# The sync queue issues the next tile's codes ahead of a tile's down codes and scales

## The chip, the cores and the metric

One core of one Trainium2 chip runs the whole kernel. The metric is the device time of one execution in microseconds; less is better. The engines are TensorE (PE, with its weight loads as PEld), VectorE (DVE), ScalarE (ACT), GpSimd (POOL) and SyncE (SP), which here only issues transfers.

## The reference

Two transformer layers on 2,048 tokens of width 512. The change touches only the second stage of the first layer, a feed-forward block whose weights are int4 codes with one scale for each group of 128 inputs:

```python
x = x + L0_attn(layernorm(x), wq, wk, wv, wo)
x = x + L0_ffn(layernorm(x), gate_q, gate_s, up_q, up_s, down_q, down_s)
x = x + L1_attn(layernorm(x), ...)     # power series branch and a dense swiglu branch
x = x + L1_ffn(layernorm(x), router_w, router_b, A, Bm)
# L0_ffn, H = 512, I = 1792, G = 128
Wg, Wu, Wd = dequant(gate_q, gate_s), dequant(up_q, up_s), dequant(down_q, down_s)
out = (silu(x @ Wg.T) * (x @ Wu.T)) @ Wd.T
```

## The kernel before

The kernel has two phases. The attention phase ends at about 533 us of the profiled span, and the token phase does all the rest. The first part of the token phase is the int4 feed-forward. Its 1,792 hidden channels are 14 tiles of 128, and the 2,048 tokens are four blocks of 512. Work goes in 56 units, each one tile for one block, in three rounds (`GROUPS0`): tiles 0 to 4, then 5 to 8, then 9 to 13. Within a round the order is block by block, so every tile of a round is first needed in the round's first four or five units, and then stays in the on-chip memory for the other three blocks. Tile i is first used in unit `FIRST0[i]`: 0 to 4 in the first round, 20 to 23 in the second, 36 to 40 in the third. Rounds therefore open with a burst of new weights and then run for 15 or so units without any.

Each tile needs three transfers, all issued by SP, each into a pair of buffers that tiles take in turn:

- `gate_up(i)` (line 724): the gate and up codes, 512 KB, into `RGI`.
- `down(i)` (line 728): the down codes, 256 KB, into `RDI`.
- the scale line (742): the down scales spread over the partitions, 256 KB, into `SC`.

ScalarE turns the codes into floats with `codes(i)` (line 859), which counts `s_q`. It does so in the middle of unit `FIRST0[i] - 1`, between its two calls of `leave`. VectorE multiplies down codes and scales in `down_scale(i)` (line 1072) in unit `FIRST0[i]`. One unit later ScalarE makes the high half, `down_high(i)` (line 866), and VectorE the low half, `down_low(i)` (line 1077), which counts `s_dl`.

A unit n has two halves, m = 2n (gate) and m = 2n + 1 (up). Each half is four partial products in PSUM banks 0 to 3, one for each group of 128 inputs, since each has its own scale. TensorE fills a bank with two matmuls (lines 1387 and 1389). ScalarE empties the first two banks of the half (`leave`, line 878) and VectorE the last two (`leave`, line 1050), which adds to what ScalarE wrote. A bank must be empty before TensorE can fill it for the next half. GpSimd adds the two sums (`total`, line 793) and makes the low half of the product (`low`, line 797). TensorE's down matmuls (lines 63 to 65) follow three units behind, and in most units of the early blocks a tile of tokens is normalised and transposed too (lines 846, 1267, 852, 1040).

SP executes its program in order, and a wait of SP holds back everything behind it. Before the change its loop is, for tile i: wait until `codes(i - 2)` has freed the `RGI` buffer, issue `gate_up(i)`, wait until `down_low(i - 2)` has freed the `SC` and `RDI` buffers, issue `down(i)` and the scales.

Of the kernel before, what the change touches and what calls it, by code (L numbers as in the profile page):

```python
# [21 lines left out]
P = 128  # L22
D = 512
# [8 lines left out]
F0 = 1792  # L32
# [601 lines left out]
class TokenPhase:  # L634
# [85 lines left out]
    def sync(self, sp):  # L720
        d = self.d

        def gate_up(i, src, n):
            sp.dma_start((self.RGI if src is d["gu0"] else self.RG)[:, n % 2, :], src[i // 2, i % 2]
                         ).then_inc(self.s_rg[n % 2], 16)

        def down(i, src, n):
            sp.dma_start((self.RDI if src is d["d0"] else self.RD)[:, n % 2, :],
                         src[i // 2][:, i % 2 * D:(i % 2 + 1) * D]).then_inc(self.s_rd[n % 2], 16)

        for i in range(F0 // P):
            if i >= 2:
                sp.wait_ge(self.s_q, i - 1)
            gate_up(i, d["gu0"], i)
            if i == 0:
                sp.dma_start(self.sgu[:, :], d["sgu0"]).then_inc(self.s_cst, 16)
                sp.dma_start(self.disc[:, :], d["disc"].to_broadcast([P, G])).then_inc(self.s_cst, 16)
                sp.dma_start(self.point[:, :], d["point"]).then_inc(self.s_cst, 16)
            if i >= 2:
                sp.wait_ge(self.s_dl, i - 1)  # L740
            down(i, d["d0"], i)
            sp.dma_start(self.SC[:, i % 2, :], d["sd0"][i // 2:i // 2 + 1, i % 2 * D:(i % 2 + 1) * D].to_broadcast([P, D])
                         ).then_inc(self.s_sc[i % 2], 16)
        sp.dma_start(self.RA[:, :, :], d["ra"]).then_inc(self.s_ecst, 16)
        sp.dma_start(self.rb[:, :], d["rb"].to_broadcast([P, E8])).then_inc(self.s_ecst, 16)
        sp.dma_start(self.iota[:, :], d["iota"]).then_inc(self.s_ecst, 16)
        sp.wait_ge(self.s_q, 13)
        sp.dma_start(self.RG[:, 0, :], d["ug"]).then_inc(self.s_rg[0], 16)
        sp.wait_ge(self.s_q, 14)
        gate_up(0, d["gu1"], 15)  # L750
        sp.wait_ge(self.s_dl, 13)
        sp.dma_start(self.SC[:, 0, :], d["bm"]).then_inc(self.s_sc[0], 16)
        for m in range(G + 1):
            if m < 2:
                sp.wait_ge(self.s_dl, 13 + m)
            else:
                sp.wait_ge(self.s_fl, m - 1)
            sp.dma_start(self.RD[:, m % 2, :], d["fuse"][m]).then_inc(self.s_rd[m % 2], 16)
        for i in range(F1 // P):
            if i == 1:  # L760
                sp.wait_ge(self.s_ugl, 1)
            if i >= 2:
                sp.wait_ge(self.s_gul, i - 1)
            if i >= 1:
                gate_up(i, d["gu1"], 15 + i)
            if i < 2:
                sp.wait_ge(self.s_fl, 6 + i)
            else:
                sp.wait_ge(self.s_el, i - 1)
            down(i, d["d1"], 21 + i)  # L770
        for j in range(0, NT, 2):
            sp.wait_ge(self.s_y, j + 2)
            sp.dma_start(self.out[j:j + 2].rearrange("a p n -> p a n"), self.X[:, j:j + 2, :]).then_inc(self.s_st, 16)
        sp.wait_ge(self.s_st, 16 * NT // 2)
# [811 lines left out]
```

## Time and profile before

| | us |
|---|---|
| median of three runs | 1438.09 |
| the runs | 1434.58 to 1438.46 |
| the profiled execution | 1435.56 |
| its span on the core | 1433.8 |
| TensorE busy in the span | 1341.1 (94%) |
| VectorE busy | 905.6 (63%) |
| ScalarE busy | 746.3 (52%) |
| GpSimd busy | 358.1 (25%) |
| ScalarE idle until gate and up codes landed | 17.2 in 5 waits |

The span is what the rows below are measured in: times in them count from its start. The execution as a whole took 1.8 us more than its span. Busy shares are means over stages that are limited by different things; the five waits in the last line all lie in the openings of the three rounds.

### The profile page before, as it was taken

To read this page: it belongs to the slowest core of one execution; us is meant where nothing else is said; L and a number is where in the kernel's file an instruction comes from. 1 tells how busy PE (TensorE), PEld (TensorE's weight loads), DVE (VectorE), ACT (ScalarE), POOL (GpSimd) and SP (SyncE) were. 2 spreads that over 40 slices of the span, in tenths; PEclk is the share of its full clock that TensorE was granted. 3 is DMA by queue.
4 is the path that set the end of the run, shared out by engine and by line. 5 is a ranking of instruction groups with operands and counts; after the bars stand their busy time and mean duration, and the time that the engine had idled before them with its cause. 6 is when DMAs were issued, how large, how long until landed. Compare 5 with 4: busy or idle time off the path is not lost.

```text
span 1433.8 us, 22302 instructions
## 1 busy us (share of the span) xinstructions
PE 1341.1 (94%) x8176; PEld 1110.6 (77%) x8176; DVE 905.6 (63%) x1641; ACT 746.3 (52%) x1512; POOL 358.1 (25%) x262
## 2 busy tenths in 40 slices
PE   4999999999999966899999999999999999999996
PEld 3788888888888744678778778777888888888885
DVE  6888888888888745776676677776532223223435
ACT  4776676776867727566655656643221121123333
POOL 4010100101000003566666666631011030120000
PEclk9999999999999988999999999999999999999998
DMA  3200000000000002300120130010010020000001
GB/s 143 98 1 1 1 0 0 0 0 0 0 0 0 1 20 85 103 1 1 45 74 0 45 104 9 9 52 23 0 45 22 1 65 2 9 15 0 30 30 59
DMA packets 15495, 39.24 MB, mean 27 GB/s; under 512 B 2240, under 2 KB 2624, under 8 KB 14912
## 3 DMA queue, kind: packets, MB, share of 16 engines
q1 hardware_dynamic: 15424, 38.30, 8.1%
q8 instruction: 44, 0.72, 0.2%
q14 instruction: 27, 0.22, 0.1%
HBM read 34.10 MB, written 4.19 MB: 27 GB/s over the span
## 4 chain that ended last, share of the span: by engine, by line
PE 49%; DVE 6%; ACT 2%; DMA 2%; issue 2%; POOL 1%; SPq 0%; DVEq 0%; ACTq 0%; POOLq 0%
PE PB L63 12%; PE PB L65 12%; PE PB L64 12%; PE PB L1387 6%; PE PB L1389 5%; DMA tRGI<-in_gu 1%; DVE tT L1050 1%; PE PB L1267 1%; DVE X L1067 1%; PE PB L1356 1%; ACT tT L878 1%; DVE tst L1024 1%; ACT tXN L846 1%; DVE tHL L1092 0%; DVE tDL L1077 0%
## 5 line engine op out<-in xcount | busy, mean ns | idle before, releaser
L1050 DVE SCALAR_TENSOR_TENSOR tT<-PB,tsgu,tT 128x512 f32<-128x512 f32 x224 | 157.7, 745 | 114.2 <-PE PB L1389 89.1
L793 POOL TENSOR_TENSOR tT<-tT 128x512 f32<-128x512 f32 x112 | 168.2, 1502 | 150.0 <-DVE tT L1050 150.0
L1387 PE MATMUL PB<-tXTH,tQ 128*128 128x512 f32 x448 | 178.9, 399 | 26.1 <-DVE tT L1050 19.2
L878 ACT ACTIVATE tT<-PB,tsgu 128x512 f32<-128x512 f32 x224 | 142.0, 686 | 112.6 <-PE PB L1389 102.1
L330 ACT ACTIVATE PR<-PB,nmx 128x128 f32<-128x128 f32 (+1 forms) x512 | 173.9, 429 | 35.3 <-DVE nmx L421 32.9
L1389 PE MATMUL PB<-tXTL,tQ 128*128 128x512 f32 x448 | 176.5, 394 | 0.0
L268 POOL TENSOR_TENSOR RA<-RA,RB 128x512 f32<-128x512 f32 x32 | 45.0, 1405 | 391.2 <-DVE RB L396 391.2
L1231 DVE TENSOR_TENSOR tHF<-PB,tSG 128x512 f32<-128x512 f32 x40 | 27.7, 692 | 180.8 <-PE PB L65 180.8
L421 DVE TENSOR_REDUCE nmx<-PB 128x2 f32<-128x512 f32 (+1 forms) x192 | 128.4, 684 | 17.1 <-PE PB L524 9.1
L1387 PEld LDWEIGHTS PB<-tXTH,tQ 128*128 128x128 f32 x448 | 84.9, 189 | 54.5 <-DVE tT L1050 26.8
L63 PE MATMUL PB<-tXTH,tGUH 128*128 128x512 f32 x320 | 125.2, 391 | 0.0
L65 PE MATMUL PB<-tXTH,tGUL 128*128 128x512 f32 x320 | 124.6, 389 | 0.0
L64 PE MATMUL PB<-tXTL,tGUH 128*128 128x512 f32 x320 | 124.5, 389 | 0.0
L541 PE MATMUL PB<-ident,PR 128*128 128x128 f32 x768 | 115.6, 276 | 4.1 <-ACT PR L330 2.8
L63 PE MATMUL PB<-WH,aXTH 128*128 128x256 f32 x384 | 114.7, 299 | 1.5 <-DVE aXTL L375 1.2
L64 PE MATMUL PB<-WL,aXTH 128*128 128x256 f32 x384 | 109.8, 286 | 0.0
L65 PE MATMUL PB<-WH,aXTL 128*128 128x256 f32 x384 | 109.7, 286 | 0.0
L1389 PEld LDWEIGHTS PB<-tXTL,tQ 128*128 128x128 f32 x448 | 84.9, 190 | 16.4
L541 PEld LDWEIGHTS PB<-ident,PR 128*128 128x128 f32 x768 | 85.8, 141 | 13.3 <-issue 7.0
L988 ACT ACTIVATE tSG<-PB 128x512 f32<-128x512 f32 x40 | 23.9, 598 | 133.9 <-PE PB L65 133.9
L427 DVE COPY PT<-PB 128x512 f32<-128x512 f32 x128 | 85.5, 684 | 11.8 <-PE PB L541 11.0
L63 PE MATMUL PB<-tDH,tHH 128*128 128x512 f32 x224 | 89.4, 399 | 0.0
(171 smaller groups left out, 3136.6 us busy)
## 6 DMA issues: line engine op xcount, KB each, us to landing
tRGI<-in_gu SPq DMA_DIRECT2D x14, 512.0 KB, 4.8
tRG<-in_gu SPq DMA_DIRECT2D x10, 512.0 KB, 3.5
X<-in_x SPq DMA_DIRECT2D x8, 512.0 KB, 3.4
out<-X SPq DMA_DIRECT2D x8, 512.0 KB, 2.8
tRDI<-in_d SPq DMA_DIRECT2D x14, 256.0 KB, 2.7
tSC<-in_sd SPq DMA_DIRECT2D x14, 256.0 KB, 4.3
X<-in_wqkvo SPq DMA_DIRECT2D x3, 1024.0 KB, 7.3
tRD<-in_d SPq DMA_DIRECT2D x10, 256.0 KB, 3.2
```

Source lines behind the costliest of these rows:

```text
L63: nc.tensor.matmul(out, lhs[0], rhs[0], start=first, stop=False)
L64: nc.tensor.matmul(out, lhs[0], rhs[1], start=False, stop=False)
L65: return nc.tensor.matmul(out, lhs[1], rhs[0], start=False, stop=last)
L330: ins = nc.scalar.activation(PR[:, j, h * w:(h + 1) * w], SC[j][:, h * w:(h + 1) * w], ACT.Exp, bias=nmx[:, j, h:h + 1])
L421: nc.vector.tensor_reduce(nmx[:, j, 0:heads], SC[j][:, :].rearrange("p (h n) -> p h n", h=heads), axis=AXX, op=ALU.max, negate=True).then_ ...
L427: nc.vector.tensor_copy(PT[:, u % 2, 2 * j - 2:2 * j, P:384], TP[n % 2][:, :].rearrange("p (h n) -> p h n", h=2)).then_inc(tp_free[n % 2], 1)
L541: ins = nc.tensor.transpose(TP[n % 2][:, c * P:(c + 1) * P], PR[:, j, c * P:(c + 1) * P], ident[:, :])
L793: nc.gpsimd.tensor_tensor(t[:, 0, :], t[:, 0, :], t[:, 1, :], ALU.add).then_inc(self.s_sum, 1)
L878: nc.scalar.activation(self.T[:, m % 4, p, :], PB[k][:, :], ACT.Identity, scale=self.sgu[:, c:c + 1]).then_inc(self.s_ta, 1)
L1050: nc.vector.scalar_tensor_tensor(t, PB[k][:, :], self.sgu[:, c:c + 1], t, ALU.mult, ALU.add).then_inc(self.s_tv, 1)
L1387: nc.tensor.matmul(PB[k][:, :], self.Q[i % 6][:, g, k, :], self.XTH[:, b, k, :], start=True, stop=False)
L1389: nc.tensor.matmul(PB[k][:, :], self.Q[i % 6][:, g, k, :], self.XTL[:, b, k, :], start=False, stop=True).then_inc(self.s_gu, 1)
```

## The change

SP's loop is shifted by one between the two kinds of transfer. In step i it now issues `gate_up(i)` and then the down codes and scales of tile i - 1, and it has one step more. The waits are the same for each transfer: `gate_up(i)` for `codes(i - 2)`, `down(i)` for `down_low(i - 2)`. Only what stands in front of what in SP's queue differs. Nothing else in the kernel is changed.

```diff
-        for i in range(F0 // P):
-            if i >= 2:
-                sp.wait_ge(self.s_q, i - 1)
-            gate_up(i, d["gu0"], i)
+        for i in range(F0 // P + 1):
+            if i < F0 // P:
+                if i >= 2:
+                    sp.wait_ge(self.s_q, i - 1)
+                gate_up(i, d["gu0"], i)
             if i == 0:
                 sp.dma_start(self.sgu[:, :], d["sgu0"]).then_inc(self.s_cst, 16)
                 sp.dma_start(self.disc[:, :], d["disc"].to_broadcast([P, G])).then_inc(self.s_cst, 16)
                 sp.dma_start(self.point[:, :], d["point"]).then_inc(self.s_cst, 16)
-            if i >= 2:
-                sp.wait_ge(self.s_dl, i - 1)
-            down(i, d["d0"], i)
-            sp.dma_start(self.SC[:, i % 2, :], d["sd0"][i // 2:i // 2 + 1, i % 2 * D:(i % 2 + 1) * D].to_broadcast([P, D])
-                         ).then_inc(self.s_sc[i % 2], 16)
+            if i >= 1:
+                if i >= 3:
+                    sp.wait_ge(self.s_dl, i - 2)
+                down(i - 1, d["d0"], i - 1)
+                sp.dma_start(self.SC[:, (i - 1) % 2, :], d["sd0"][(i - 1) // 2:(i + 1) // 2, (i - 1) % 2 * D:((i - 1) % 2 + 1) * D
+                                                                  ].to_broadcast([P, D])).then_inc(self.s_sc[(i - 1) % 2], 16)
```

## Rows read from the trace of the kernel before

**Rows 1.** The page, part 1: busy time, share, instructions.
```profile
PE 1341.1 (94%) x8176; PEld 1110.6 (77%) x8176; DVE 905.6 (63%) x1641; ACT 746.3 (52%) x1512; POOL 358.1 (25%) x262
```

**Rows 2.** Waits, 470 to 920 us: waiter, releaser, us in total, times, longest.
```profile
ACT tQ L859 <- DMA tRGI<-in_gu: 17.2, 5, 3.9
```

**Rows 3.** Timeline of ScalarE: start, duration, work, idle before it.
```profile
548.92 1.04 ACT L859 CAST tQ<-tRGI 128x1024 fp32r<-128x1024 int32 x1
...
562.96 0.62 ACT L866 CAST tDH<-tSC 128x512 fp32r<-128x512 f32 x1 [1.17 <-DVE tSC L1072]
567.44 1.04 ACT L859 CAST tQ<-tRGI 128x1024 fp32r<-128x1024 int32 x1 [3.87 <-DMA tRGI<-in_gu]
...
578.13 1.05 ACT L859 CAST tQ<-tRGI 128x1024 fp32r<-128x1024 int32 x1 [3.27 <-DMA tRGI<-in_gu]
...
695.87 1.05 ACT L859 CAST tQ<-tRGI 128x1024 fp32r<-128x1024 int32 x1
...
713.09 1.04 ACT L859 CAST tQ<-tRGI 128x1024 fp32r<-128x1024 int32 x1 [3.59 <-DMA tRGI<-in_gu]
...
820.64 1.05 ACT L859 CAST tQ<-tRGI 128x1024 fp32r<-128x1024 int32 x1 [3.22 <-DMA tRGI<-in_gu]
...
831.32 1.05 ACT L859 CAST tQ<-tRGI 128x1024 fp32r<-128x1024 int32 x1 [3.26 <-DMA tRGI<-in_gu]
```

**Rows 4.** Timeline of SP's queue, the same columns.
```profile
562.12 0.43 SPq L724 DMA_DIRECT2D tRGI<-in_gu  x1
...
708.02 0.43 SPq L724 DMA_DIRECT2D tRGI<-in_gu  x1
...
815.94 0.43 SPq L724 DMA_DIRECT2D tRGI<-in_gu  x1
...
835.46 1.85 SPq L742 DMA_DIRECT2D tSC<-in_sd  x1
```

**Rows 5.** The page, part 6: issues, KB each, median us to landing.
```profile
tRGI<-in_gu SPq DMA_DIRECT2D x14, 512.0 KB, 4.8
...
tSC<-in_sd SPq DMA_DIRECT2D x14, 256.0 KB, 4.3
```

**Rows 6.** Timeline of TensorE's matmuls.
```profile
564.30 0.50 PE L1387 MATMUL PB<-tXTH,tQ 128*128 128x512 f32 x1 [3.38 <-DVE tT L1050]
...
576.90 0.50 PE L1387 MATMUL PB<-tXTH,tQ 128*128 128x512 f32 x1 [2.60 <-DVE tT L1050]
...
714.87 0.47 PE L1387 MATMUL PB<-tXTH,tQ 128*128 128x512 f32 x1 [1.61 <-ACT tT L878]
...
721.77 0.54 PE L1387 MATMUL PB<-tXTH,tQ 128*128 128x512 f32 x1 [2.27 <-DVE tT L1050]
...
822.42 0.47 PE L1387 MATMUL PB<-tXTH,tQ 128*128 128x512 f32 x1 [1.25 <-ACT tT L878]
...
829.32 0.50 PE L1387 MATMUL PB<-tXTH,tQ 128*128 128x512 f32 x1 [2.28 <-DVE tT L1050]
...
833.10 0.47 PE L1387 MATMUL PB<-tXTH,tQ 128*128 128x512 f32 x1 [1.01 <-ACT tT L878]
```

**Rows 7.** Timeline of VectorE.
```profile
569.17 1.41 DVE L1050 SCALAR_TENSOR_TENSOR tT<-PB,tsgu,tT 128x512 f32<-128x512 f32 x2 [4.34 <-ACT tT L878]
...
714.83 1.41 DVE L1050 SCALAR_TENSOR_TENSOR tT<-PB,tsgu,tT 128x512 f32<-128x512 f32 x2 [4.06 <-ACT tT L878]
...
840.73 1.78 DVE L1072 TENSOR_TENSOR tSC<-tRDI,tSC 128x512 f32<-128x512 int32 x1
```

**Rows 8.** Windows, TensorE alone: stretch, length, busy (instructions), granted clock, DMA share, GB/s.
```profile
565.10:571.70 6.60, 4.91 (x14) 0.50 0.19 75
...
721.70:728.00 6.30, 6.22 (x20) 0.73 0.45 151
```

**Rows 9.** The page, part 5: ScalarE's `leave`, busy us, mean ns of one, idle before it.
```profile
L878 ACT ACTIVATE tT<-PB,tsgu 128x512 f32<-128x512 f32 x224 | 142.0, 686 | 112.6 <-PE PB L1389 102.1
```

**Rows 10.** Tile `tSC`: VectorE's products, duration ns min/median/max.
```profile
L1072 DVE TENSOR_TENSOR tSC<-tRDI,tSC x14: 681/1778/1786, 554.2 to 840.7; 128x512 f32<-128x512 int32 x14
```

## Prediction

> **What bounds the kernel.** I read the page first, for the share of each engine: TensorE is busy 94% of the span, nobody else over 63% [rows 1]. So a microsecond counts only if it ends as idle time of TensorE, or as time in which its clock was not at full speed. About 90 us of the span are such idle time. The second view is the list of waits over the int4 feed-forward, for what a transfer holds up: ScalarE stands 17.2 us in 5 waits for gate and up codes [rows 2]. That is the most this change can remove there, since it touches no other work. The third view is the timeline of each engine around those five waits, to see what of 17.2 us reaches TensorE.
>
> The five are tiles 3 and 4 in the opening of the first round (3.87 and 3.27 us), tile 8 in the second (3.59), tiles 12 and 13 in the third (3.22 and 3.26) [rows 3]. Each looks the same. SP issues the codes of tile i directly behind the down codes and scales of tile i - 1, which wait for `down_low(i - 3)`. For tile 3 that is 562.12, the transfer takes about 5 us, and ScalarE, which came to `codes(3)` near 563.5, starts at 567.44 [rows 3, 4]. But the buffer these codes go into was free far earlier: `codes(1)`, which frees it, ended at 549.96, 12 us before the issue [rows 3].
>
> **The change, transfer by transfer.** It adds no instruction and no byte: 14 codes, 14 down codes and 14 scales before and after. It swaps neighbours in one queue, and I take each new issue time from the waits that then stand in front.
>
> *Gate and up codes.* `gate_up(3)` no longer stands behind `down(2)`. It goes out when `codes(1)` ends, near 550.0, and lands by 555 with the 4.8 us median of such a transfer [rows 5]; ScalarE wants it at 563.5. `gate_up(4)` then stands behind `down(2)` and its scales, in the place that `gate_up(3)` had, 562.12 [rows 4], and lands by 567.4; ScalarE will want it near 572. `gate_up(8)` goes out when `codes(6)` ends, 696.9 [rows 3], where it went out at 708.02 [rows 4]; wanted at about 709.5. `gate_up(12)` does likewise, behind `codes(10)`, one round later. `gate_up(13)` takes the place that `gate_up(12)` had, 815.94 [rows 4], lands by 821, and is wanted near 825. The tightest of the five has 4 us to spare, so all five waits go. What they cost in TensorE's time is worked out below.
>
> *Down codes and scales.* They can now be held by a codes buffer. Within a round this costs nothing: `gate_up(i + 1)` waits for `codes(i - 1)`, done a unit and more before the `down_low(i - 2)` that `down(i)` waits for anyway. Tile 1's go out behind `gate_up(2)`, about 4 us later than before, and are needed some 16 us after that. Tiles 6 and 10 stand now behind the first codes of the next round, which wait for its first `codes`. They go out at the opening of the round and no longer at the end of the burst before, 90 and 66 us later, yet 16 us before their product is due. The cover is that distance; it would be gone if a transfer of 4.3 us [rows 5] took four times as long. The tightest distance is tile 13's: its scales were issued at 835.46 (an issue that itself took 1.85 us) and used at 840.73 [rows 4, 7], 5.3 us for a median landing of 4.3. Issue and use both move with the stage, the issue by more than the use, so I cost this at 0, with 0 to 1 us in the range. Who waits for a late `down(i)` is `down_scale`, behind it on VectorE the next `leave`, and then TensorE.
>
> *The start.* The first codes of tile 1 now stand ahead of tile 0's down codes and scales, but all of these follow the constants for which ScalarE waits first, so nothing ahead of them changes: 0, bounded by half a microsecond each way, about one issue of 0.43 us [rows 4].
>
> **From ScalarE's idle time to TensorE's.** ScalarE's next work after `codes` is `leave` of the unit's second half, so VectorE's `leave`, GpSimd's sum, and a bank of TensorE hang on it. I take the rounds one by one.
>
> *First round.* TensorE is limited by VectorE here and idles anyhow. Behind tile 3's wait, TensorE began the half at 564.30, when VectorE released a bank [rows 6]; that does not move. ScalarE, free at about 564.5, would empty the first bank at 564.8 and not at 568.4, but VectorE needs the third bank. Six matmuls from 564.30, those past 565.1 at the half clock of that stretch (0.50 granted [rows 8]; 0.43 us each and not 0.23), put it at 566.6, for 569.17 before [rows 7]: 2.6 us. The transposition behind the half's eighth matmul can go at 567.2; it went when ScalarE had released its bank, 0.69 us [rows 9] after 568.4, so at 569.1: 1.9 us. It leads to VectorE's next work, so this round's first term is between 1.9 us and, if the clock were full, 3.4; I take 2.1. Behind tile 4's wait, TensorE began its half at 576.90 [rows 6], so ScalarE's `leave`, which followed `codes(4)` at 579.1 [rows 3], could come at 577.4. VectorE's came 0.8 us behind it (as 569.17 behind 568.4), at 579.9, and could at 578.5; the transposition came 0.7 behind it, at 579.8, and could when TensorE's half is through, 578.8. That is 1.0 to 1.4, and I take 1.2. Round one: 3.3 us, from 2.9 to 4.8.
>
> *Second round.* Here TensorE has work of its own to go on with. Behind tile 8's wait it idled 1.61 us for ScalarE at 714.87, and then 2.27 us for VectorE at 721.77 [rows 6]. The second is the end of VectorE's chain that began at 714.83, 4.06 us idle [rows 7]: accumulation, low part, product, next `leave`. ScalarE gains its 3.59 less some 0.2 for which it would wait for TensorE anyway, the chain shifts by 3.4, and so does the matmul at 721.77. TensorE then arrives about 2 us sooner and still waits about 1. Behind 721.70 the granted clock was 0.73 over 6.3 us [rows 8], that is 0.27 x 6.3 = 1.7 us of work lost, after 4 us of idle time in the nine before. With only 1 us of it left, this likely goes as well; I put in two thirds, 1.1. Round two: 4.5, from 3.4 (the dip stays) to 5.1.
>
> *Third round.* The same first step: 1.25 us of idle at 822.42 goes, and the matmul at 829.32 comes 3.0 sooner [rows 6] (3.22 less 0.2). Then tile 13's wait, whose end TensorE awaited 1.01 us at 833.10 [rows 6]. ScalarE would be over 5 us sooner there, so TensorE is held by its own work alone: 3.0 + 1.0 = 4.0, and three short waits of 0.1 us behind it go, 4.2. No dip of the clock lies here. Round three: 4.2, from 3.5 to 4.6.
>
> Sum: 3.3 + 4.5 + 4.2 = 12.0 us of the 17.2. Behind each opening TensorE is nearly always busy, and every other engine's work there hangs on it, so nothing takes the gain back. From the profiled execution's own 1435.56 this gives 1423.6. That execution was 2.5 us under the median of the runs and within their spread, and from the median the sum would be 1426.1. I forecast 1425.0.
>
> **A cost that moves by itself.** VectorE's product of down codes and scales took 0.68 us at least and 1.78 at the median of 14 [rows 10]: 1.1 us more wherever GpSimd was at work on the same instant's data. The Trainium skill ("GPSIMD Engine Reference", Key points) says that GpSimd shares its on-chip memory interfaces with VectorE and contends with VectorE instructions of two such inputs, as this product is; the trace agrees. By that page the new timing could bring such meetings where none was. In terms of the rows: the chains above keep their order against GpSimd, because both hang on the same `leave`, so I leave this out of the sum; one meeting more or less in each round is 1.1 us each way, and it is the main reason why the range is wide.
>
> **The rivals.**
>
> *The wait is handed on (0.17).* The codes are there, but VectorE's chain (product, low part, statistics, each met by GpSimd) sets the next bank, and TensorE gains half: 1 us for each of tiles 3 and 4, 2.3 in round two, 2.6 in round three, 6.9 in all, and 1429. For it: in the first round TensorE waits for VectorE at 564.30 and 576.90 [rows 6] whatever the codes do. Against it: in the other rounds VectorE had stood idle 4 us for ScalarE [rows 7].
>
> *Nothing to be measured (0.06).* The transfers land no earlier in effect, or all of it goes into waits for VectorE: under 4.3 us, 1431.3 to 1438. Against it speak the 12 us between free buffer and issue.
>
> *All of it and more (0.08).* 17.2 us and both dips of the clock: 1418. Against it: tiles 3 and 4 wait in a stretch that VectorE limits.
>
> *Slower (0.03).* TensorE's clock. It fell to 0.50 for 6.6 us in round one and for part of a stretch in round two [rows 8], behind idle time of 3.38 and 2.27 us [rows 6], but not in round three behind a like 2.28. So where it falls depends on more than the idle time. A fall costs up to 0.50 x 6.6 = 3.3 us where TensorE has work. The change moves every idle gap that is left; there are about five, and if falls opened at four or more of them that had none, the 12 us would be eaten, with five 1440. Against it: the change takes idle time away and adds none. The Trainium skill ("TensorE: Matmul & The Clock Gate", Part 1) calls half speed the default that activity releases, which would speak for fewer falls; of where they come here only the rows tell.
>
> **Chances.** The forecast, 9 to 15 us gained, has 0.66; the rivals 0.17, 0.06, 0.08 and 0.03. About 0.3%, 4.3 us, is what a measurement of this kernel can tell from no change. Faster by more: 0.66 + 0.17 + 0.08 = 0.91; the same 0.06; slower 0.03. The range is from 1420, where the high ends of the three rounds (14.5) meet the lower base, to 1431, where the handed-on wait meets the higher base; it leaves out most of the second and third rivals and the slower one, under 2 in 10.
>
> **What the changed profile would show.** The waits of ScalarE for gate and up codes are gone or under 2 us in all. SP issues the codes of tile 3 near 550, of tile 8 about 11 us before the down codes of tile 7, and tile 10's down codes at the opening of round three. TensorE's idle time for ScalarE at 714.87, 822.42 and 833.10 has vanished, while that for VectorE behind it is 1 us. In the first round, TensorE's idle time ahead of the half at 564.30 still stands. VectorE never waits for down codes or scales. I would be wrong if VectorE's products of down codes waited for a transfer, if new clock falls stood in rounds two and three, or if the five waits were gone and TensorE's idle time was not less by some 10 us.

## The result and the profile after

| | before | changed |
|---|---|---|
| median of the runs, us | 1435.21 (5) | 1424.61 (5) |
| the runs | 1431.79 to 1438.46 | 1422.55 to 1425.64 |
| the profiled execution | 1435.56 | 1425.64 |
| its span | 1433.8 | 1423.9 |

The ratio is 0.9921, with a 95% interval of 0.9903 to 0.9938: 11.3 us less (8.9 to 13.9), where 12.0 were summed and 1425.0 was forecast. Among the changed kernel's five runs the profiled one was the slowest.

The page after, part 1, answers to [rows 1]: no engine has more or fewer instructions, the busy times are within 4 us of those before, and the share of TensorE is what it was in a span 9.9 us shorter.

```profile
PE 1341.8 (94%) x8176; PEld 1114.4 (78%) x8176; DVE 903.4 (63%) x1641; ACT 748.0 (53%) x1512; POOL 358.3 (25%) x262
```

Where the 9.9 us came from is read off SP's queue. In the changed kernel's timeline of that queue (start, duration, work), the first row opens the token phase, 690.17 is the first transfer of the second round and 793.31 that of the third:

```profile
533.25 0.34 SPq L724 DMA_DIRECT2D tRGI<-in_gu  x1
...
549.55 0.33 SPq L724 DMA_DIRECT2D tRGI<-in_gu  x1
563.56 0.33 SPq L728 DMA_DIRECT2D tRDI<-in_d  x1
...
564.40 0.43 SPq L724 DMA_DIRECT2D tRGI<-in_gu  x1
...
690.17 0.33 SPq L724 DMA_DIRECT2D tRGI<-in_gu  x1
...
696.52 0.33 SPq L724 DMA_DIRECT2D tRGI<-in_gu  x1
706.75 0.33 SPq L728 DMA_DIRECT2D tRDI<-in_d  x1
...
793.31 0.33 SPq L724 DMA_DIRECT2D tRGI<-in_gu  x1
793.68 0.43 SPq L728 DMA_DIRECT2D tRDI<-in_d  x1
```

The same three marks in the kernel before:

```profile
533.09 0.34 SPq L724 DMA_DIRECT2D tRGI<-in_gu  x1
...
690.59 0.33 SPq L724 DMA_DIRECT2D tRGI<-in_gu  x1
...
798.51 0.33 SPq L724 DMA_DIRECT2D tRGI<-in_gu  x1
```

The first mark is the start of the token phase, and each of the others is the moment when a round's first `codes` ends, so the stretch between two marks holds one round's opening. The first went from 157.50 to 156.92 us, the second from 107.92 to 103.14, and the rest of the span from 635.3 to 630.6. So the three rounds gave 0.6, 4.8 and 4.7 us (the token phase began 0.2 later). Forecast were 3.3, 4.5 and 4.2. The total is near, and the first round's part is not.

SP did what the order says. The codes of tile 3 went out at 549.55 (562.12 before, [rows 4]), those of tile 4 behind tile 2's down codes at 564.40, those of tile 8 at 696.52, 10 us ahead of tile 7's down codes, and tile 10's down codes at 793.68. In the list of waits ScalarE's for codes is gone altogether, and VectorE waits for no transfer.

TensorE after the change, in the openings of the rounds (start, duration of the first matmul behind a gap, the gap and what ended it), answers to [rows 6]:

```profile
555.80 0.79 PE L1389 MATMUL PB<-tXTH,tQ 128*128 128x512 f32 x1 [1.19 <-DVE tT L1052]
...
565.50 0.80 PE L1389 MATMUL PB<-tXTH,tQ 128*128 128x512 f32 x1 [2.54 <-DVE tT L1052]
...
576.19 0.80 PE L1389 MATMUL PB<-tXTH,tQ 128*128 128x512 f32 x1 [3.21 <-DVE tT L1052]
...
586.63 0.50 PE L1389 MATMUL PB<-tXTH,tQ 128*128 128x512 f32 x1 [0.49 <-DVE tT L1052]
...
718.01 0.50 PE L1389 MATMUL PB<-tXTH,tQ 128*128 128x512 f32 x1 [1.09 <-DVE tT L1052]
...
821.14 0.50 PE L1389 MATMUL PB<-tXTH,tQ 128*128 128x512 f32 x1 [1.09 <-DVE tT L1052]
```

In rounds two and three one gap of 1.09 us is left in each opening, for VectorE, and none for ScalarE. In round one the gaps for VectorE stand, and the matmul behind each of the first three takes 0.8 us instead of 0.5: it ran at the half clock (a window over the first, 555 to 560 us, has 0.50 granted). The windows over TensorE (stretch, length, busy, granted clock, DMA share, GB/s) say for how long. Of the kernel before:

```profile
545.00:600.00 55.00, 40.25 (x165) 0.94 0.26 77
...
690.00:740.00 50.00, 46.12 (x194) 0.97 0.28 85
```

and of the changed one:

```profile
545.00:600.00 55.00, 44.86 (x166) 0.84 0.25 77
...
690.00:740.00 50.00, 48.91 (x215) 1.00 0.26 85
```

In the opening of round one the clock fell from a mean of 0.94 to 0.84 of full speed, and three halves of units ran at half clock where one stretch of 6.6 us had. In round two it rose from 0.97 to 1.00. Whether this explains the missing 2.7 us was open, and with it whether the sum was right by more than luck.

### The profile page after: what moved, and what is told of

Read it like the earlier page. It is cut to its first block, busy times and chain, and to the rows that moved or that the text cites. A ratio compares the mean times of both kernels' runs of the same rounds, so it can differ in the third digit from the quotient of the medians.

```text
span 1423.9 us, 22302 instructions
## 1 busy us (share of the span) xinstructions
PE 1341.8 (94%) x8176; PEld 1114.4 (78%) x8176; DVE 903.4 (63%) x1641; ACT 748.0 (53%) x1512; POOL 358.3 (25%) x262
## 4 chain that ended last, share of the span: by engine, by line
PE 51%; DVE 6%; ACT 2%; issue 2%; POOL 1%; DMA 1%; SPq 0%; DVEq 0%; POOLq 0%; ACTq 0%
PE PB L63 12%; PE PB L64 12%; PE PB L65 12%; PE PB L1389 6%; PE PB L1391 6%; DVE tT L1052 1%; DVE X L1069 1%; PE PB L1269 1%; PE PB L1358 1%; ACT tT L880 1%; DVE tst L1026 1%; ACT tXN L848 1%; DVE tHL L1094 0%; DVE tAR L1103 0%; POOL tHL L799 0%
## 5 line engine op out<-in xcount | busy, mean ns | idle before, releaser
L1391 PEld LDWEIGHTS PB<-tXTL,tQ 128*128 128x128 f32 x448 | 86.1, 192 | 17.2
```

What stands on the lines that cost most here:

```text
L1391: nc.tensor.matmul(PB[k][:, :], self.Q[i % 6][:, g, k, :], self.XTL[:, b, k, :], start=False, stop=True).then_inc(self.s_gu, 1)
```

## Experiments

Two theories of round one were set against each other. A: the waits went and the chain became some 3 us shorter, but TensorE's clock fell at the gaps that were left, and this took most of it back. B: VectorE's chain took the wait over. Below, "the wait of unit 4" is the matmul at 587.05 in the trace of before and 586.63 after, when TensorE gets its bank for unit 4's second half; its distance from SP's first issue in the token phase measures the opening of round one: 53.96 us before, 53.38 after.

**The new order in round one alone, and in rounds two and three alone.** SP's loop was written with the two kinds of transfer as separate calls, each with its own wait as before.

```diff
 # round one alone
+for i in range(14):
+    if not 1 <= i <= 5: codes_in(i)
+    if i < 5: codes_in(i + 1)
+    down_in(i)
 # rounds two and three alone
+for i in range(14):
+    if i <= 5: codes_in(i)
+    if 5 <= i < 13: codes_in(i + 1)
+    down_in(i)
```

> SP's new order for the transfers of the first round's tiles only (codes of tiles 1 to 5 ahead of the down codes before them); the order of before from tile 6 on. The changed kernel's profile shows that round one gave only 0.4 us (its last wait of TensorE moved from 587.05 to 586.63), where 3.3 us were forecast, and that three halves there ran at half clock where one had. Theory A (clock): the waits of ScalarE for tiles 3 and 4 go, 7.1 us, the chain is about 3 us shorter at full clock, and what comes out is between 0 and 3.5 us faster than before, depending on where the clock falls in an execution. Theory B (VectorE's chain takes the wait over): 0 to 1 us faster in every execution. Either way the three waits for tiles 8, 12 and 13 are still there, 10 us.

Measured: 1432.50, ratio 0.9978 (0.9966 to 0.9990), 3.2 us less (1.4 to 4.9). The waits for tiles 8, 12 and 13 are there, 9.8 us. In its profile (an execution of 1432.80 us) the wait of unit 4 came 53.47 us after the first issue, the clock from 545 to 600 us was 0.90, and round one as a whole took 158.50 us, where it took 157.50 before. That execution is shorter because the token phase began sooner, at 529.55 and not at 533.09 us: the clock from 500 to 528 us was 1.00, where it was 0.87 in the kernel before. The edit does not touch that stretch.

> The order of before up to tile 5, the new order from there. Both theories: 9.5 us faster than before (4.8 in round two, 4.7 in round three, as between the two profiles), so nearly all of the change's gain; the waits for tiles 3 and 4, 7.1 us, are still there. If instead about 7 us came out, round one would carry a real share of the change.

Measured: 1425.98, ratio 0.9932 (0.9912 to 0.9953), 9.8 us less (6.7 to 12.6). Its list of waits (waiter, releaser, us in total, times, longest) shows round one's two waits and no others for codes:

```profile
ACT tQ L868 <- DMA tRGI<-in_gu: 7.3, 2, 3.8
```

So rounds two and three carry nearly all of the gain, 9.5 us by the profiles and 9.8 by this run. The new order in round one alone made the kernel 3.2 us faster over its 12 runs, more than the "0 to 1" that B allowed; but its one profile shows no such gain inside round one, so this run does not decide between A and B.

**Both kernels again, for a second profile.** No edit.

> The kernel before once more, for a second profile of round one's clock. Theory A: the half-clock stretches between 545 and 600 us need not lie where they lay (565.1 to 571.7), nor be one. Theory B: they lie in the same place, and the clock is not what differs.

> The changed kernel once more, for a second profile. Theory A: with other places or another number of half-clock stretches in round one than three, its length changes by about 1.6 us for each half of eight matmuls that runs at the other level. Theory B: round one keeps its length.

Measured: before, 1434.66 us. The wait of unit 4 came at 53.68 and the clock from 545 to 600 us was 0.94, both as the first time. A had thought that the place of the falls could differ; here it did not. The changed kernel: 1419.96 us, with 50.35 for the wait of unit 4 and 0.94 for the clock. Its token phase began at 531.79 and not at 533.25, so 1.5 us of its shorter time lie ahead of the phase. From SP's first issue to the first of round two it took 153.78 us, where the first profile had 156.92. Its windows:

```profile
545.00:600.00 55.00, 44.45 (x183) 0.94 0.25 77
```

The same program, in round one, was 3.1 us shorter with the clock at 0.94 than with it at 0.84. Against the kernel before, which had 0.94 in both its profiles, round one was 3.5 to 3.7 us shorter. The matmuls behind its first three gaps took 0.5 us, where the first profile had 0.8; two falls came only later in the second and the third of these halves:

```profile
554.63 0.51 PE L1389 MATMUL PB<-tXTH,tQ 128*128 128x512 f32 x1 [1.19 <-DVE tT L1052]
...
562.71 0.50 PE L1389 MATMUL PB<-tXTH,tQ 128*128 128x512 f32 x1 [3.38 <-DVE tT L1052]
...
572.77 0.50 PE L1389 MATMUL PB<-tXTH,tQ 128*128 128x512 f32 x1 [2.71 <-DVE tT L1052]
```

From each of these matmuls to the matmul behind the next gap it took 8.08, 10.06 and 9.37 us, where the first profile had 9.70, 10.69 and 10.44. This is what A says and B does not: round one did not keep its length. A third profile of the same program, from its timed repeat further down, is like the first: a clock of 0.84, 53.62 us to the wait of unit 4, and 157.16 us for round one.

**Extra matmuls in round one's gaps.** They keep TensorE busy where it is idle anyway, in the kernel before and in the changed one.

```diff
+                # second halves (m = 2n + 1) of units 1, 2, 3
+                for _ in range({3: 4, 5: 8, 7: 12}.get(m, 0)):
+                    nc.tensor.matmul(PB[7][:, :], self.Q[0][:, 0, 0, :], self.XTH[:, 0, 0, :], start=True, stop=True)
                 for k in bank_order(m):
```

> The kernel before with 4, 8 and 12 extra matmuls of 512 columns on TensorE ahead of the second halves of units 1, 2 and 3, where it waits for VectorE; they write a bank that nobody reads before it is begun anew, so the output is the same. They keep TensorE busy in gaps that are idle anyway. Theory A (clock): round one has fewer stretches at half clock than the profile of before (one, 6.6 us), and the kernel is 0 to 2 us faster than before. Theory B: no difference, within 0.5 us, or slower by the extra work.

Measured: 1435.94, ratio 0.9995 (0.9982 to 1.0009), no difference. Its profile does not have fewer half-clock stretches, so this half of A's expectation failed: the clock was 0.93 over 545 to 600, with the first unit at half speed and another fall behind 568 us. TensorE still stood for ScalarE there, 2.36 us, behind the wait for tile 3's codes, which no extra matmul precedes:

```profile
569.29 0.66 PE L1267 MATMUL PB<-ident,tXN 128*128 128x128 f32 x4 [2.36 <-ACT tT L878]
```

The half ahead of that wait ran at full clock here and at half clock in the kernel before. Its last matmul, before and with the extra matmuls:

```profile
566.81 0.63 PE L1389 MATMUL PB<-tXTL,tQ 128*128 128x512 f32 x1
```

```profile
566.54 0.40 PE L1391 MATMUL PB<-tXTL,tQ 128*128 128x512 f32 x1
```

The half began at 564.30 and at 564.80. ScalarE, held by the codes of tile 3, came to its `leave` at 568.39 and at 568.56, and VectorE to its own at 569.17 [rows 7] and at 569.34. So the full clock gained nothing there: even the slow half was through before ScalarE was back. Round one as a whole was longer in this profile, 161.04 us; 1.5 us of that lie ahead of its first matmul, and 1.5 behind 600 us, where the clock fell too.

> The same extra matmuls in the changed kernel. Theory A: the three half-clock stretches of round one go, the three halves take 1.8 us and not 3.4, and the kernel is 2 to 4 us faster than the changed one, 12 to 14 us faster than before; against the filled kernel before it gains 12 us or more, the sum that was forecast. Theory B: round one keeps its length, since VectorE sets it, and the kernel stands 10.5 us under before, as the changed one does.

Measured: 1421.19, ratio 0.9897 (0.9882 to 0.9912), 14.8 us less than before. The wait of unit 4 came at 49.02. The windows, and round one's gaps:

```profile
545.00:600.00 55.00, 48.18 (x213) 1.00 0.24 77
600.00:690.00 90.00, 87.63 (x388) 0.98 0.04 12
```

```profile
554.22 0.51 PE L1391 MATMUL PB<-tXTH,tQ 128*128 128x512 f32 x1 [0.26 <-DVE tT L1052]
...
562.32 0.51 PE L1391 MATMUL PB<-tXTH,tQ 128*128 128x512 f32 x1 [1.58 <-DVE tT L1052]
...
571.75 0.50 PE L1391 MATMUL PB<-tXTH,tQ 128*128 128x512 f32 x1 [0.63 <-DVE tT L1052]
```

With the clock full throughout, the opening of round one was 4.9 us shorter than before, 4.4 shorter than in the changed kernel's first profile and 1.3 shorter than in its second. 24 matmuls that compute nothing made the kernel 3.4 us faster by the medians (on different chips; by the ratios to before, 0.9897 against 0.9921, as much). B expected that nothing would change. All five runs of the filled kernel lie between 1420.78 and 1422.01; the changed kernel, timed on other chips, has one execution below them, 1419.96, and eleven above, 1422.55 to 1427.06. Some 1.5 us came back behind, in 600 to 690 us, where a fall stood (0.98) that neither profile of the kernel before has, nor any of the three of the change.

**Codes two tiles ahead.**

```diff
+codes_in(0); codes_in(1)
+for i in range(14):
+    if i + 2 < 14: codes_in(i + 2)
+    down_in(i)
```

> Codes two tiles ahead of the down codes, not one. No codes can go out sooner for it, since their buffer is the limit, but down codes and scales now wait for codes(i): tile 5's and 9's go out with the rounds' first codes and are due some 9.5 us later, all others near the middle of the unit before their use. The forecast costed held-back down codes at nothing. If that is right, this stands within 1 us of the changed kernel; if held-back down codes are dear, it is slower than that by 2 us or more, and VectorE's products of down codes wait for a transfer.

Measured: 1424.56, ratio 0.9919 (0.9906 to 0.9933), the same as the changed kernel. The down codes of tile 5 went out at 691.14 and their product began at 700.30, without a wait. Held-back down codes cost nothing to be seen at 9 us of distance either.

**Filling the start of the phase as well.** 36 small matmuls on TensorE ahead of the first transpositions, without and with round one's filling; and the changed kernel again beside them.

```diff
+        for _ in range(36):
+            nc.tensor.matmul(PB[7][:, 0:P], self.ident[:, :], self.X[:, 0, 0:P], start=True, stop=True)
         for t in range(4):
             turn(0, t, t)
```

> The changed kernel once more, timed on the same chip as the two below, so that they can be compared with it: 10 to 12 us under before.

> The changed kernel with 36 extra matmuls of 128 columns on TensorE at the very start of the token phase, where it waits about 8 us for the first normalised tokens; they write a bank that nobody reads before it is begun anew. If the clock is what lengthens the start (0.57 granted between 533 and 545 us in the profiles, and half speed in the first unit of two of them), the sixteen transpositions and the first unit run at full clock and 1.5 to 3 us go. If the start hangs on ScalarE and VectorE alone, nothing changes, or TensorE's extra work delays it by up to 1 us.

> Both fillings in the changed kernel. The clock theory: the two gains add up, 3.5 for round one and 1.5 to 3 for the start, 5 to 6.5 us under the changed kernel, about 1419; and the profile has no stretch below full clock from 545 to 600 us. The rival, that round one is as long as VectorE makes it: no better than the start's filling alone.

Measured on one chip, before at 1435.93: the changed kernel 1423.79 (ratio 0.9919), with the start filled 1423.96 (0.9921), with both 1420.87 (0.9900, interval 0.9884 to 0.9916). In the windows of the kernel with the start filled the clock is full at the start (0.57 in the changed kernel, in 533 to 545) and falls in round one all the same:

```profile
533.00:545.00 12.00, 9.59 (x83) 1.00 0.70 222
545.00:600.00 55.00, 43.91 (x168) 0.88 0.25 77
```

From SP's first issue to the first matmul on codes it took 12.5 us, where it took 12.9 with the slow clock. So the start hangs on ScalarE and VectorE, and its slow clock cost 0.4 us at most; the expected 1.5 to 3 us were wrong. Both fillings together are worth what round one's is alone, 2.9 us on this chip. The rival's words in the last expectation, no better than the start's filling alone, are refuted by 3.1 us. The version with round one's filling only, 1421.19 us, is by its median as fast as any tried and faster than both kernels.

## Why the prediction was right, step by step

**The total: near, and in part by luck.** Rounds two and three gave more than their terms, 9.5 us for 8.7, and round one less in two of three profiles; the two misses have opposite signs. The forecast of 1425.0 also lay between two sums, 1423.6 from the profiled execution and 1426.1 from a median of before that two more runs moved from 1438.09 to 1435.21. The range's low end is rounded as well: 14.5 us off 1435.56 are 1421.1, not 1420.

**The five waits all go: right.** 17.2 us of ScalarE's waiting became none. The codes of tiles 3, 4 and 8 went out within 2.3 us of the times worked out; tile 13's went at 810.73 and not at 815.94, since the change had by then moved everything ahead of it.

**Held-back down codes cost nothing: right,** as the order two ahead shows beyond the change. Tile 13's distance was 5.7 us (scales issued at 824.66, product at 830.40), where 5.3 were read before.

**Second round, 4.5: it was 4.8.** Both terms are in the rows. TensorE's remaining gap is 1.09 us, where about 1 was said, and the clock's fall behind 721.70 [rows 8] is gone whole, where two thirds were put in. **Third round, 4.2: it was 4.7,** with one gap of 1.09. (Its own terms, 3.0, 1.0 and three times 0.1, add up to 4.3.)

**First round, 3.3: 0.6 in the profile of the change, 3.7 in its second one, 0.3 in its third.** This is the term that was mis-sized. The working took the half-clock stretch of the trace of before, 565.1 to 571.7 [rows 8], as given, and shifted the chain around it. The mechanism was right: the round is 3.5 to 3.7 us shorter at the clock it had before, and its opening 4.9 when the clock is held full. But the clock does not stay where it was. In the profile of the change three halves of units ran wholly or mostly at half clock, up to 3.4 us each for 1.8, and because no wait for codes lay behind them any more, each of them lengthened the chain. In the kernel before, the same filling won nothing: there the slow half ends, at 567.4, before ScalarE is back from its wait, at 568.4, and at full clock VectorE's next work came no sooner. This is shown at tile 3's wait alone, and the filling in the kernel before did not keep the clock full elsewhere.

**The rivals.** The slower rival, TensorE's clock, named the true mechanism and the true place, the gaps that are left, and came to a quarter of what it needed. The handed-on wait did not come: in rounds two and three VectorE's chain shifted whole. GpSimd's meetings with VectorE's products were rearranged a little: of tiles 8 and 12 the product now took 0.68 us instead of 1.78, and TensorE had no gap behind either. Tile 2's took 0.68 for 1.75 in the first profile of the change and 1.78 in the third, and round one differed by 0.2 us between the two.

Open is why the clock falls at one gap of round one and not at another, and why one program shows 0.84 in two of its executions and 0.94 in a third. Open is also where the 3.2 us of the new order in round one alone come from, since its one profile has them ahead of the token phase.

## What to carry to other kernels

When one queue issues transfers whose buffers are freed at different times, look at each issue for which wait it really stood behind; a transfer stood here 12 us behind another's buffer, and swapping neighbours cost nothing. When times of single executions are compared, look first at where the touched stretch begins: stretches that no edit touched differed here by up to 3.8 us. A wait that is removed exposes what it had hidden: in the trace of before, a stretch at half clock is cheap if a wait lies behind it, so price the chain once at full and once at half clock and keep both ends. Where TensorE waits in short gaps on a chain that it itself is part of, a few matmuls without use can be worth more than they cost.

## What the runs showed of the hardware

- 24 matmuls without use, 0.23 us apart, so 5.5 us of TensorE's time at full clock, shortened the changed kernel by 3.4 us by the medians. The granted clock from 545 to 600 us was 1.00 with them; without them it was 0.84 in two of three profiles.
- A single program had, in three profiled executions, a mean granted clock over those 55 us of 0.84, 0.84 and 0.94; the last was the fastest, 1419.96 us against 1425.64 and 1424.31. The kernel before had 0.94 both times.
- Before the change a transfer stood 12 us in SP's queue behind another buffer's wait: its own buffer was free at 549.96 and it went out at 562.12. With its neighbours swapped it went out at 549.55.
- Full clock in the first 12 us of the phase in place of 0.57 changed nothing in the time (1423.96 against 1423.79).
